# Pairs of conv tiles, packed rows of 62, one-pass packing, pixel groups of 112, half of the first butterfly on VectorE, and a new order of all engines in a fused binary-convolution and wavelet kernel

**Profile.** The page is one execution under the profiler, slowest core; times in us unless marked ns, Lnnn a source line. Parts: engine busy times, 40 slices in busy tenths (PEclk is TensorE's granted clock), DMA queues, the critical chain, the costliest instruction groups (busy, mean ns, idle before and its releaser), DMA issues.

```text
span 698.9 us, 11554 instructions
## 1 busy us (share of the span) xinstructions
PE 494.3 (71%) x4688; PEld 240.8 (34%) x4688; DVE 489.8 (70%) x472; ACT 336.3 (48%) x502; POOL 232.0 (33%) x108
## 2 busy tenths in 40 slices
PE   0372879797779685868878786877778686794740
PEld 0231344344334342423434342433334242442310
DVE  2360656798879695867759887877759785888744
ACT  5231446655545545535555555545455553553430
POOL 2000000427262514425251524426251423535682
PEclk9885889999989998987979899989979998998755
DMA  8988853626859575675849576675948477561334
GB/s 229 170 178 142 166 105 52 107 43 110 213 99 215 92 171 137 117 188 91 220 75 212 114 143 172 101 200 93 220 75 210 106 134 185 77 165 48 89 72 116
DMA packets 82598, 95.28 MB, mean 136 GB/s; under 512 B 66438, under 2 KB 66830, under 8 KB 82544
## 3 DMA queue, kind: packets, MB, share of 16 engines
q1 hardware_dynamic: 82544, 94.53, 63.7%
HBM read 27.98 MB, written 25.69 MB: 77 GB/s over the span
## 4 chain that ended last, share of the span: by engine, by line
SPq 33%; DMA 25%; PE 16%; ACT 10%; issue 8%; DVE 5%; POOL 3%; POOLq 0%; ACTq 0%; DVEq 0%
DMA xin<-in_x 15%; SPq L263 9%; SPq L272 9%; PE cv L749 9%; SPq L241 8%; DMA planes<-planes 7%; SPq L284 4%; ACT wrap L394 3%; PE lb L825 3%; DVE res L677 2%; DMA planes<-pk 2%; ACT band L402 2%; POOL half L356 2%; ACT spt L418 2%; PE lb L791 1%
## 5 line engine op out<-in xcount | busy, mean ns | idle before, releaser
L749 PE MATMUL cv<-planes,wl 128*64 128x392 f16 x2304 | 266.4, 370 | 54.3 <-DMA planes<-pk 35.8
L364 POOL TENSOR_TENSOR res<-res,xin 128x1568 f32<-128x1568 f32 x30 | 106.8, 3560 | 305.1 <-DVE res L677 305.1
L749 PEld LDWEIGHTS cv<-planes,wl 128*64 128x64 f16 x2304 | 130.1, 119 | 180.9 <-issue 80.7
L479 ACT ACTIVATE qb<-cv 128x392 f16<-128x392 f32 x192 | 93.2, 491 | 178.2 <-PE cv L749 178.2
L624 DVE SCALAR_TENSOR_TENSOR xin<-cv,scale,xin 128x392 f32<-128x392 f32 x192 | 117.5, 619 | 78.7 <-PE cv L757 77.7
L356 POOL TENSOR_TENSOR half<-band 128x784 f32<-128x784 f32 x64 | 121.2, 1923 | 148.3 <-ACT band L402 148.3
L825 PE MATMUL lb<-spa,wps 64*64 64x392 f32 x512 | 69.0, 618 | 75.8 <-ACT band L402 57.7
L633 DVE SCALAR_TENSOR_TENSOR xin<-qb,bscale,xin 128x1568 f32<-128x1568 f16 x48 | 106.5, 2219 | 0.0
L383 ACT ACTIVATE sgn<-xin,pr 128x1568 f16<-128x1568 f32 x32 | 51.2, 1601 | 82.1 <-DMA xin<-in_x 76.8
L677 DVE SCALAR_TENSOR_TENSOR res<-half,obias 128x784 f32<-128x784 f32 x64 | 70.2, 1143 | 11.1 <-POOL half L356 11.1
L662 DVE TENSOR_TENSOR spt<-spt,sig 98x1024 f32<-98x1024 f32 x16 | 41.7, 2608 | 41.3 <-ACT sig L436 41.3
(11 more groups left out here) (76 smaller groups left out, 278.8 us busy)
## 6 DMA issues: line engine op xcount, KB each, us to landing
xin<-in_x SPq DMA_DIRECT2D x64, 392.0 KB, 7.4
out<-res SPq DMA_DIRECT2D x64, 392.0 KB, 4.8
planes<-pk SPq DMA_DIRECT2D x64, 210.0 KB, 3.7
planes<-planes SPq DMA_DIRECT2D x32, 420.0 KB, 4.1
planes<-wrap SPq DMA_DIRECT2D x128, 49.0 KB, 3.1
planes<-planes SPq DMA_DIRECT2D x32, 103.1 KB, 2.8
planes<-planes SPq DMA_DIRECT2D x32, 99.4 KB, 3.8
xin<-in_wnat SPq DMA_DIRECT2D x1, 864.0 KB, 9.7
```

The costliest lines, as they stand in the source:

```text
L364: nc.gpsimd.tensor_tensor(res[:, im, :], res[:, im, :], xin[:, l % SLOTS, im, :], ALU.add).then_inc(s_out, 1)
L479: nc.scalar.activation(qb[:, n, :], cv[:, n % RING, 0:TN], ACT.Copy, scale=STEP / PACK).then_inc(s_q, 1)
L749: one = nc.tensor.matmul(cv[f * C:(f + 1) * C, bank, 0:TN].rearrange("p (r w) -> p r w", w=W), wl[:, v, k, :], pl[:, row:row + TR, col:col ...
```

**Timings so far.**

| | before |
| --- | --- |
| median of 3 runs, us | 698.48 (694.25 to 699.09) |
| the profiled execution, us | 700.67, span 698.9 |
| busy: TensorE, VectorE, ScalarE, GpSimd, us | 494.3, 489.8, 336.3, 232.0 |
| chain that ended last, by engine | SPq 33%, DMA 25%, PE 16%, ACT 10%, issue 8%, DVE 5% |
| mean granted clock of TensorE | 0.866 |
| DMA | 95.28 MB in 82,598 packets, 66,438 of them under 512 B |

**Computes.**

```python
def _L0_conv_ref(x, ...):
    residual = x
    out = binary_activation(x + bias0)                     # forward value: sign
    out1 = conv3x3(out, binarize_weight(w0))               # sign(w) * mean|w|
    out2 = conv3x3(shift4(out, 1), binarize_weight(w1))
    out3 = conv3x3(shift4(out, 3), binarize_weight(w2))
    s = out1 + out2 + out3
    bn = (s - rmean.reshape(c)) * (gamma.reshape(c) * lax.rsqrt(rvar.reshape(c) + BN_EPS)) + beta.reshape(c)
    out = bn + residual
    out = out + bias1
    out = jnp.where(out > 0, out, a * out)
    out = out + bias2
    return out

def _L1_conv_ref(x, ...):
    identity = x
    ll, lh, hl, hh = haar_dwt(x)
    wav = jnp.concatenate([ll, lh, hl, hh], axis=1)
    fused = jax.nn.relu(bn_eval(conv1x1(wav, fusion_w, fusion_b), bn1_g, bn1_b, bn1_m, bn1_v))
    avg_sp = jnp.mean(fused, axis=1, keepdims=True)
    max_sp = jnp.max(fused, axis=1, keepdims=True)
    sp_in = jnp.concatenate([avg_sp, max_sp], axis=1)
    sp_map = lax.conv_general_dilated(sp_in, sa_w, (1, 1), ((3, 3), (3, 3)), ...)
    spatial_out = jax.nn.sigmoid(sp_map) * fused
    avg_ch = jnp.mean(spatial_out, axis=(2, 3), keepdims=True)
    max_ch = jnp.max(spatial_out, axis=(2, 3), keepdims=True)
    ch_map = jax.nn.sigmoid(mlp(avg_ch) + mlp(max_ch))     # mlp: 64 -> 4 -> 64
    channel_out = ch_map * spatial_out
    projected = jax.nn.relu(bn_eval(conv1x1(channel_out, proj_w, proj_b), bn2_g, bn2_b, bn2_m, bn2_v))
    reconstructed = haar_idwt(ll_o, lh_o, hl_o, hh_o)      # the four quarters of projected
    return reconstructed + identity
```

**Modification.** Constants, buffers and the order of every engine change. The conv is worked in 6 steps of two tiles each, with one quotient, two correction matmuls and one addition per step; the rows of packed signs are 62 wide with the wrapped columns in them, so the copy into a separate wrapped buffer goes, and the column rolls are DMAs of one contiguous run per partition. Packing is one multiply-add on VectorE plus two narrow ones for the wrapped columns. Pixels are transposed in 7 groups of 112 instead of 8 of 98. One of the two halves of the first butterfly stage goes from GpSimd to VectorE. A load brings both images of a pair and waits for the stores of the pair that had its slot; in SyncE's order it stands behind the plane copies of the next pair's first roll and ahead of the second roll. The unchanged second stage, additions and projections are reordered. The diff is cut to its core; where the old order is taken out, only the new one is shown.

```diff
...
 PACK = 1536.0
 STEP = 2.0 ** -24
 
-RS = 60
+HALO = 3
+RS = HALO + W + HALO
 ROWS = H + 2
-X0 = 2
-WS = 64
-WX0 = 4
-WHALO = 3
+X0 = HALO
+RUN = (HH - 1) * RS + W
 
 TR = 7
 TILES = HH // TR
 TN = TR * W
-STEPS = VAR * TILES
-RING = 4
+DUOS = TILES // 2
+STEPS = VAR * DUOS
 PASSES = 6
+CENTRE_FIRST = (1, 0, 2, 3, 5, 4)
 
 R2, W2 = HH // 2, W // 2
 Q = R2 * W2
-NJ = 4
-QJ = Q // NJ
-NG = 2 * NJ
+GP = 4 * W2
+NG = 2 * Q // GP
+NI = 2 * NG
 NB = 4
 K7 = 7
 ORDER = (1, 0)
 
 SLOTS = 5
 PROJ_BANK = (0, 0, 2, 0)
-SIGNS_AT = {0: 3}
-PACK_AT = {0: 5}
 NEAR, FAR = 0, 2
...
-        wrap = sb("wrap", [P, HH * WS], F16)
-        qb = sb("qb", [P, STEPS, TN], F16)
+        qb = sb("qb", [P, VAR * TILES, TN], F16)
         fused = sb("fused", [P, 2, Q])
-        spin = sb("spin", [QJ, 2, 2, NG])
-        sig = sb("sig", [QJ, 2, NG])
-        spt = sb("spt", [QJ, NG, P])
+        spin = sb("spin", [GP, 2, NI])
+        sig = sb("sig", [GP, NI])
+        spt = sb("spt", [GP, NG, P])
...
-            def load(pair, im):
+            def load(pair):
                 k = pair % SLOTS
+                if pair >= SLOTS:
+                    for im in range(2):
+                        sp.wait_ge(s_st[im], 32 * (pair - SLOTS) + 32)
                 for f in range(2):
-                    sp.dma_start(xin[f * C:(f + 1) * C, k, im:im + 1, :], xv[f][:, 2 * pair + im:2 * pair + im + 1, :]) \
-                      .then_inc(s_x[k][im], 16)
-
-            def plane0(pair, pp):
-
-
-                sp.wait_ge(s_pk, pair + 1)
+                    sp.dma_start(xin[f * C:(f + 1) * C, k, :, :], xv[f][:, 2 * pair:2 * pair + 2, :]).then_inc(s_x[k], 16)
+
...
+            def base_plane(pair):
+
+                if not live(pair):
+                    return
+                pp = pair % 2
+                sp.wait_ge(s_pk, 3 * pair + 3)
+                if pair >= 2:
+                    sp.wait_ge(s_conv, STEPS * (pair - 2) + DUOS)
                 for f in range(2):
                     src = pk[f * C:(f + 1) * C, :]
                     sp.dma_start(planes[0:C, pp, 0, (1 + f * HH) * RS:(1 + (f + 1) * HH) * RS], src).then_inc(s_e0[pp], 16)
                     sp.dma_start(planes[C:P, pp, 0, f * HH * RS:(f + 1) * HH * RS], src).then_inc(s_e0[pp], 16)
 
...
+            def column_shifts(pair, v):
+
+                if not live(pair):
+                    return
+                s, pp = SHIFT[v], pair % 2
+                free_plane(pair, v)
+                for g, of in ((2, X0 - s), (3, X0 + s)):
+                    for f in range(2):
+                        to = (1 + f * HH) * RS + X0
+                        sp.dma_start(planes[g * GROUP:(g + 1) * GROUP, pp, v, to:to + RUN],
+                                     pk[f * C + g * GROUP:f * C + (g + 1) * GROUP, of:of + RUN]) \
+                          .then_inc(s_roll[pp][v - 1], 16)
+
...
+                free_plane(pair, v)
+                sp.wait_ge(s_e0[pp], 64 * (pair // 2) + 64)
...
-                period(p, p % 2)
+                column_shifts(p, 2)
+                row_shifts(p, 2)
+                upper(p, 2)
+                if p == 0:
+                    sp.dma_start(toep[:, :, :], band7).then_inc(s_toep, 16)
+                store(p - 3, 0)
+                base_plane(p + 1)
+                store(p - 3, 1)
+                column_shifts(p + 1, 1)
+                row_shifts(p + 1, 1)
+                if live(p + 2):
+                    if p + 2 == SLOTS - 1:
+                        sp.wait_ge(s_set, 6)
+                    load(p + 2)
+                upper(p + 1, 1)
             for im in range(2):
...
+            def first_stage(l, k):
...
+                    pool.wait_ge(s_band, 4 * l + 2)
...
-                                        (ALU.add, ALU.subtract)[k]).then_inc(s_half, 1)
+                to = half[:, :, 0, :].rearrange("p i (r a w) -> p i r a w", a=2, w=W2)[:, :, :, k, :]
+                nc.gpsimd.tensor_tensor(to, band[:, :, 0, :].rearrange(rows, w=W2),
+                                        band[:, :, 1, :].rearrange(rows, w=W2),
+                                        (ALU.add, ALU.subtract)[k]).then_inc(s_halfP, 1)
...
+            for l in range(PAIRS):
+                first_stage(l, 0)
+                first_stage(l, 1)
+                add_identity(l, 0)
+                add_identity(l, 1)
...
-            def wrapped(pair, pp):
-
-                act.wait_ge(s_pk, pair + 1)
-                if pair:
-                    for v in (1, 2):
-                        act.wait_ge(s_roll[1 - pp][v - 1], 64 * (pair - 1 - (1 - pp)) + 128)
-                src = pk[:, :].rearrange("p (r c) -> p r c", c=RS)
-                for to, of, n in ((WX0, X0, W), (WX0 - WHALO, X0 + W - WHALO, WHALO), (WX0 + W, X0, WHALO)):
-                    nc.scalar.copy(wrapv[:, :, to:to + n], src[:, :, of:of + n]).then_inc(s_wrap, 1)
...
+            def quotients(p, j):
+
+                if not live(p):
+                    return
+                if j % DUOS == 0 and p:
+                    v = j // DUOS
+                    act.wait_ge(s_accB, VAR * (p - 1) + v + 1)
+                    act.wait_ge(s_cor, STEPS * (p - 1) + DUOS * (v + 1))
+                act.wait_ge(s_conv, STEPS * p + j + 1)
+                t = j % DUOS * 2
+                nc.scalar.activation(qb[:, 2 * j:2 * j + 2, :], cv[:, t:t + 2, 0:TN], ACT.Copy,
+                                     scale=STEP / PACK).then_inc(s_q, 1)
...
+            for p in range(-2, PAIRS + 3):
+                bands(p - 2, 3)
+                negative(p, 0)
+                spatial_map(p - 1)
+                if p == -1:
+                    act.wait_ge(s_w, 16)
+                    nc.scalar.activation(wl[:, :, :, :].rearrange("p a b c -> p (a b c)"), wstage, ACT.Sign).then_inc(s_wl, 1)
+                    act.wait_ge(s_set, 3)
+                    nc.scalar.activation(tmp[:, 6:12], tmp[:, 0:6], ACT.Sqrt).then_inc(s_sqrt, 1)
+                quotients(p + 1, 0)
+                negative(p, 1)
+                quotients(p + 1, 1)
+                channel_sums(p - 1)
+                signs(p + 2, 0)
+                signs(p + 2, 1)
+                hidden(p - 1)
+                channel_map(p - 1)
+                fuse(p)
+                quotients(p + 1, 2)
+                quotients(p + 1, 3)
+                bands(p - 1, 0)
+                keep_pixels(p)
+                bands(p - 1, 1)
+                quotients(p + 1, 4)
+                quotients(p + 1, 5)
+                bands(p - 1, 2)
 
...
-            def weigh(pair):
-
-                dve.wait_ge(s_sgn, 2 * pair + 1)
-                nc.vector.tensor_scalar(sgn[:, 1, :], sgn[:, 1, :], PACK, None, ALU.mult).then_inc(s_bs, 1)
...
+            def pack(pair):
...
+                    for v in (1, 2):
+                        dve.wait_ge(s_roll[q][v - 1], 128 * ((pair - 1) // 2) + 128)
                 dve.wait_ge(s_sgn, 2 * pair + 2)
-                nc.vector.tensor_tensor(pk[:, :].rearrange("p (r c) -> p r c", c=RS)[:, :, X0:X0 + W],
-                                        sgn[:, 0, :].rearrange("p (r w) -> p r w", w=W),
-                                        sgn[:, 1, :].rearrange("p (r w) -> p r w", w=W), ALU.add).then_inc(s_pk, 1)
+                dst = pk[:, :].rearrange("p (r c) -> p r c", c=RS)
+                src = sgn[:, :, :].rearrange("p i (r w) -> p i r w", w=W)
+                for to, of, n in ((X0, 0, W), (0, W - HALO, HALO), (X0 + W, 0, HALO)):
+                    nc.vector.scalar_tensor_tensor(out=dst[:, :, to:to + n], in0=src[:, 1, :, of:of + n], scalar=PACK,
...
+            def add_a(p, j):
...
-                    dve.wait_ge(s_accA, STEPS * p + n - TILES + 1)
-                nc.vector.scalar_tensor_tensor(out=tile_rows(p, 0, t), in0=cv[:, n % RING, 0:TN],
-                                               scalar=scale[:, v:v + 1], in1=tile_rows(p, 0, t),
+                    dve.wait_ge(s_accA, STEPS * p + j - DUOS + 1)
+                nc.vector.scalar_tensor_tensor(out=duo_rows(p, j).rearrange("p (a b) -> p a b", b=TN), in0=cv[:, t:t + 2, 0:TN],
+                                               scalar=scale[:, v:v + 1], in1=duo_rows(p, j).rearrange("p (a b) -> p a b", b=TN),
...
-                    nc.vector.tensor_reduce(spin[:, c, :, :].rearrange("p i g -> p g i"),
-                                            spt[:, :, :].rearrange("p g (i c) -> p g i c", c=C),
...
+            def first_stage(l, k):
...
+                to = half[:, :, 1, :].rearrange("p i (r a w) -> p i r a w", a=2, w=W2)[:, :, :, k, :]
+                nc.vector.tensor_tensor(to, band[:, :, 2, :].rearrange(rows, w=W2),
+                                        band[:, :, 3, :].rearrange(rows, w=W2),
+                                        (ALU.add, ALU.subtract)[k]).then_inc(s_halfD, 1)
+
+            def second_stage(l, i, dx):
+
+                if not live(l):
+                    return
                 im = ORDER[i]
-                dve.wait_ge(s_half, 4 * l + 4)
```

(170 more changed lines are left out.)

367 lines of the change are left out of this document (131 added, 236 removed).

**Forecast.** The prediction took a 38 us loop through SyncE as the bound before, and VectorE's work of about 30.1 us plus waits after, a 33 us period: 12.7 + 15 x 33 + 100 = 608 us, range 578 to 650.

**Outcome.** The kernel now needs 15.1% less time.

The changed kernel takes 592.11 us (median; 588.37 to 594.75) against 698.79 us for the kernel before in the same runs: ratio 0.8488, 95% interval 0.8416 to 0.8559. The profiled execution has a span of 591.2 us.

What follows compares the result with a forecast made beforehand.

Steps and rivals of the forecast that it cites:

- The bound of before: In the kernel before, a loop through SyncE from packing over plane copies and load to the next packing: 38 us, the whole period.
- The period and the sum: Whole kernel: packings 33 us apart, about 100 us behind the last packing, 608 us in total.
- the ring of two double tiles: PSUM buffers between correction and addition; the waits they leave were counted in the expected period of 33 us.
- the bound after the change: Per pair in the changed kernel: the loop through SyncE falls below VectorE's work, which is about 30.1 us.
- the new loop: Packing to next packing through SyncE and the load: 5 + 5 + 3 + 9 + 5, 27 us; SyncE's round about as long.
- The work that the change saves: VectorE per pair: additions 1.2 us less, packing 0.7 less; in all 30.6 becomes about 30.1 us.
- The rival: Conv steps in PSUM: conv, quotient, correction and addition alternate, TensorE idles; period 39 us, 712 us; slower than before given 0.03.

**Why the prediction was right, and where its reasons missed.**

The main cause of the gain is that the long loop through SyncE, which issues all transfers in order, was broken by its new order. Before, the plane copies of the next pair were issued ahead of the stores and loads, so that a load landed 37.5 us after the packing before it (311.6 to 349.1), and signs and packing waited for it: 38.4 us per pair. With SyncE's order alone put back into the changed kernel, stores and load behind both rolls' plane copies, it took 704.2 us, against 700.0 for the kernel before and 592.1 for the changed one: without the new order the whole gain is gone. It is needed but not enough: given to the kernel before, an early load made it slower.

- **The bound of before** was named rightly: a loop of packing, plane copies, load, signs, packing. The turn that was read is 40.2 us long (packings at 310.62 and 350.81), as signs and packing follow the 37.5 us; the mean is 38.4. In the changed kernel with SyncE's old order ScalarE waited 13.7 us per pair for the load again, at a period of 38.8 us.
- **The period and the sum** came out close: 33 us forecast and 31.7 measured, 100 us forecast behind the last packing and 103 measured, 608 us forecast and 592 measured. For the period that is partly luck: the 33 us were VectorE's 30 and 3 for waits that the ring of two double tiles leaves, and neither sets the pace. Those waits are 1.3 us per pair (21.1/16).
- **The step that failed is the bound after the change.** The prediction put the new loop and SyncE's round at 27 us and let VectorE's work of about 30 us bind. VectorE's work was sized well (465.1/16 = 29.1 us), but it does not bind: with 2.4 us of it moved back to GpSimd the packings still stood 31.7 us apart. What binds is SyncE's round: per pair 22.4 us of issuing and 9.2 us of waiting, and never, between 200 and 500 us, a wait for the packing. The loop through the load was also sized too short. In the turn from 289.20 to 322.43 us the load is issued 15.0 us after the end of the packing, where 10 were forecast, and issue, landing, signs and packing take 15.7, where 17 were: 30.7 us instead of 27.
- **The missed term** is SyncE's wait for the row copies of the second roll. They stand behind a load of twice 784 KB, the upper copy and the column copies, and land after 9.2 us, where such copies took 3.5 us before; SyncE stands still 8.7 us per pair, the small wait for the first roll included. From 306.3 to 322.3 us the transfer engines are 83% busy, at 162 GB/s. When these copies took SyncE 6.2 us to issue instead of 2.4 (row-by-row column copies, rows of 64), the upper copy behind them still went out 16.8 us after the load's issue began, against 15.9. Page "DMA: Bandwidth & Descriptors" of the Trainium skill, section "Queues, rings and completion order", says that on each transfer engine the descriptors of one queue are consumed in ring order; the landing behind the load agrees. With the loads of eleven pairs left out the row copies landed in 2.7 us and the period was 28.5 us, and only then was VectorE busy for 96% of the time. That run takes the place in the queue and the traffic away together, so how much of the 8.7 us each of them costs stays open.
- **The work that the change saves** was rated small, 1.9 us of VectorE per pair for additions and packing, and none of it shows in the time: with a quotient and an addition per single tile and packing in two passes the kernel took 592.5 us. The two packings differ little because the multiplication that took 2.12 us before takes 0.57 us in the new order. Before, it ran beside an addition of GpSimd, from 303.78 to 306.02 us where GpSimd's addition ended at 305.59.
- **The wider reach of SyncE's order was not seen.** The load cannot simply be moved ahead: with stores and loads ahead of the second roll's copies the kernel before lost 6% (741.0 us), since TensorE then waited 5.0 us per pair for the copies behind the loads. With packing, signs and second butterfly stage moved early as well it lost 10% (771.7 us), as the moved pieces met others: PReLU rose from 1.84 to 3.12 us in the mean. So the new order gains only together with something else that the change did, and what that is was not shown. Less work per tile is not it (592.5 us without it), the butterfly's half is worth about 6 us, and contiguous copies about 17 us (608.8 us with row-by-row copies in rows of 64, which copy 3% more bytes). That leaves the order of the engines, groups of 112, the missing wrap copy on ScalarE and the conv in double steps on TensorE, none of which was undone alone.
- **The rival**, a ring of two double steps that makes the conv alternate with what follows it, did not show: VectorE waited 21.1 us in the whole run for corrected tiles, where it was 77.7 us before. The 712 us named for it come to 708 with 110 us behind the last packing (12.7 + 15 x 39 + 110).

**What to carry to other kernels.**

When transfers, their issuing queue and the engines form a loop across pairs, follow the loop from one packing to the next before counting busy time: with two engines 70% busy, taking the queue's new order back out cost the whole gain of 15%, and taking out the savings of work that were tried cost nothing. Before a large load is moved, look which copies come to stand behind it and how soon something waits for them; here that wait became the next bound, and a place that suits one program of the engines cost 6% with another. A wait that is removed without effect, as the packing's wait for its buffer here, was not part of the longest loop.

**What the runs showed of the hardware.**

Row-by-row copies of 112 bytes cost very different times by layout. In rows of 62 float16, written 2 bytes past a multiple of 4 (counted from the tensor's start), the transfer engines were busy 698 us; in rows of 64, written 8 bytes past a multiple of 128, 472 us; as contiguous runs, 0.745 x 591.2 = 440 us. The kernel before, with as many packets as the first two, written in rows of 60 at multiples of 4 from a source in rows of 64, stood at 0.637 x 698.9 = 445 us; so rows of 128 bytes on the written side are not needed for the low cost. The difference of the first two is about 16 x (698 - 472)/57,344 = 0.063 us per small packet for the layout alone (57,344 is 128 copies of 16 partitions with 28 rows), and the difference of the second and third under 0.01 us for being small. Page "DMA: Bandwidth & Descriptors" of the Trainium skill, section "Specifications", puts the least transfer for full rate at 512 B; packets of 112 B in the rows of 64 cost the kernel only 3%, so here the measurement speaks for the layout rather than the size.

GpSimd can hold VectorE up. In the kernel before with SyncE's order changed and pieces of the engines moved early, a PReLU that reads two SBUF tensors took 4.77 us beside a GpSimd addition of 3.50 us, ending 1.65 us after it; in the kernel before it took 1.84 to 1.85 us each time. Page "SBUF — State Buffer" of the Trainium skill, section "Who interferes with whom", says that a VectorE instruction with two SBUF inputs contends with a GpSimd instruction that reads SBUF, and the trace agrees. The scaling of the signs took 0.56 to 3.17 us in the kernel before and 0.57 us in the new order with two-pass packing. GpSimd's first butterfly operations rose from 1.92 us to 3.09 us each in the changed kernel, which fits but was not isolated.
